# When ScalarE copies the first columns of a group, and where TensorE places its transposes, in the second stage of an attention and feed-forward kernel

## The chip, the cores and the metric

The program runs on one core of a Trainium2 chip. The metric is the device time of one execution in microseconds (us), lower is better. Its engines are TensorE (PE in the views, PEld for its weight loads), VectorE (DVE), ScalarE (ACT), GpSimd (POOL) and SyncE (SP, whose queue starts every DMA). Each works through its own list in program order and waits on semaphores for the others.

## The reference

The kernel computes one layer over 4096 tokens of width 512:

```
q, k, v = x Wq', x Wk', x Wv'          16 heads of 128 for q, 4 for k and v
q, k    = elu(rope(q)) + 1, elu(rope(k)) + 1
state  += k v',  z += k                 a running sum over the tokens
o       = (q state) / (q z + eps)
x1      = layernorm(x + o Wo')
h       = fwht(x1 * SU_ug) / 64         Walsh-Hadamard transform, 512 wide
h       = silu(h W_gate') * (h W_up')   2048 wide, with scales
out     = layernorm(x1 + fwht(h * SU_dp) W_down' ...)
```

## The kernel before

There are three stages with a barrier between them. The first (0 to about 958 us) makes the numerators and denominators of the attention and leaves them in DRAM. The second (about 958 to 1390 us, `phase_b`) does the division, the product with Wo, the first layer norm and the first Walsh-Hadamard transform, and on the side folds the second transform into W_down. The third does the feed-forward part and the last layer norm. The change lies in the second stage alone.

That stage works on 32 tiles of 128 tokens, in 8 groups of 4; a group (`m`) is 512 tokens. The first and the last group are written out, the six between them are the turns of a loop. Every engine has a function `step(m, j, at)` for the tile `n = 4m + j`, and the list of an engine is these steps in order. In this document "step j" is the step of tile j of a group (j from 0 to 3). In step j:

- TensorE multiplies the numerators of tile j with Wo: 16 heads, three matmuls each (`oh` and `ol` are the upper and the lower part of the numerators, `woh` and `wol` those of the weights), 48 matmuls into one PSUM bank (L678). Behind one of the heads it puts the four transposes (L645) of the tile before, which wait for `x1_ready`. In step 1 it also does the four matmuls of `fold` (L663, L664), and in step 3 the eight of `transform` (L654, L655), the Hadamard product of the group before, which wait for `xs_lo`.
- ScalarE makes `oh` for the next tile (`upper`, L705, which waits until the product before last is done), and `columns` (L712) copies the transposed tile before out of PSUM into a quarter of `xs`. In step 2 it also empties the fold (`fo`, L733) and makes the upper part of the transform's input (`xsh`, L719); in step 3 it empties the transform (`evict`, L740) and makes `fh` (L725).
- VectorE adds the residual to the product of the tile before (L777), takes its statistics (L779 to L784), makes `ol` for the next tile (`lower`, L820, which waits for `oh`), normalizes (L788, which waits for GpSimd's `rstd` and gives `x1_ready`), and divides the tile after next (L816). In steps 1 and 2 it adds the two halves of the transform's butterflies (L799, L800): in step 1 it reads `xs` of the group before, in step 2 it writes `xc`. In step 3 it makes `xsl` (L811, which gives `xs_lo`) and `fl` (L837).
- GpSimd computes `rstd` (L866) for each tile, and in steps 0 and 1 the ten passes of the fold's butterflies (L875, L883, L884), which stand between the `rstd` of step 0 and that of step 1, and behind the latter.

`columns` of tile 0 overwrites the first quarter of `xs`, so it waits until VectorE has read `xs` of the group before (`bf_step`, L800 in step 1). `butterflies` in the next group's step 1 waits for all four copies (`tr_free`), and the transposes wait until the copy before last has emptied their PSUM bank.

Below, T0 to T3 are the starts of the first transpose in steps 0 to 3 of a group, and X the start of the first matmul of `transform` in its step 3.

Of the kernel before, what the change touches and what calls it, by code (L numbers as in the profile page):

```python
# [22 lines left out]
NCH = MT // CH  # L23
# [527 lines left out]
def phase_b(nc, x, wo, su, consts, wd, sd, wsd, num_d, den_d, rden_d, x1_d, x2_d, wd_d):  # L551
# [4 lines left out]
    with ctx:  # L556
# [59 lines left out]
        def heads(a, i):  # L616
            return a[:, i * (H // WP):(i + 1) * (H // WP)].rearrange("p h n -> p (h n)")

        def flat(a):
            return a.rearrange("p c t -> p (c t)")  # L620
# [8 lines left out]
        def steps(eng, step):  # L629
            for j in range(NCH):  # L630
                step(0, j, j)
            with eng.Fori(1, NM - 1) as m:
                for j in range(NCH):
                    step(m, j, NCH + j)
            for j in range(NCH):
                step(NM - 1, j, NC - NCH + j)

        @block.tensor
        def _(pe):
            def transposes(s, n, at):  # L640
                pe.wait_ge(x1_ready, n + 1)
                if at >= 2:
                    pe.wait_ge(tr_free, n - 1)
                for c in range(DC):
                    last = nc.tensor.transpose(pt[s][:, c, :], x1[s][:, c * P:(c + 1) * P], identb[:, :])  # L645
                last.then_inc(tr_done, 1)

            def transform(mt, first):
                pe.wait_ge(xs_lo, mt + 1)
                pe.wait_ge(f_w, mt + 1)  # L650
                if not first:
                    pe.wait_ge(had_free, mt * DC)
                for c in range(DC):
                    nc.tensor.matmul(ph[c][:, :], hadr[:, :], xsh[:, c, :], start=True, stop=False)  # L654
                    last = nc.tensor.matmul(ph[c][:, :], hadr[:, :], xsl[:, c, :], start=False, stop=True)  # L655
                    last.then_inc(had_done, 1)

            def fold(q):
                pe.wait_ge(f_lo, q + 1)
                pe.wait_ge(had_free, q * DC)  # L660
                for i in range(2):
                    b = slice(i * FB // 2, (i + 1) * FB // 2)
                    nc.tensor.matmul(ph[i][:, :], hadr[:, :], flat(fh[:, b]), start=True, stop=False)  # L663
                    last = nc.tensor.matmul(ph[i][:, :], hadr[:, :], flat(fl[:, b]), start=False, stop=True)  # L664
                last.then_inc(f_mm, 1)

            def step(m, j, at):
                n = m * NCH + j
                s = j % 2
                pe.wait_ge(o_lo, n + 1)  # L670
                if at >= 2:
                    pe.wait_ge(r_done, n - 1)
                k = 0
                for h in range(H):
                    if at == 0 and h % (H // WP) == 0:
                        pe.wait_ge(w_lo, h // (H // WP) + 1)
                    for a, b in ((oh, woh), (oh, wol), (ol, woh)):
                        last = nc.tensor.matmul(py[s][:, :], a[s][:, h, :], b[:, h, :], start=(k == 0), stop=(k == 3 * H - 1))  # L678
                        k += 1
                    if h == 9 and at >= 1:  # L680
                        transposes(1 - s, n - 1, at - 1)
                    if h == 12 and j == 1 and at >= NCH:
                        fold(m - 1)
                    if h == 12 and j == 3 and at >= NCH:
                        transform(m - 1, False)
                last.then_inc(y_done, 1)

            pe.wait_ge(mat_in, 32)
            pe.wait_ge(had_ready, 1)
            steps(pe, step)  # L690
            transposes(1, NC - 1, NC - 1)
            fold(NM - 1)
            transform(NM - 1, False)

        @block.scalar
        def _(act):
            def weights_hi(i):
                act.wait_ge(w_in[i % 2], 16 * (i // 2) + 16)
                nc.scalar.activation(heads(woh, i), flat(stage[i % 2][:]), ACT.Copy).then_inc(w_hi, 1)

            def upper(s, n, at):
                act.wait_ge(o_done, n + 1)
                if at >= 2:
                    act.wait_ge(y_done, n - 1)
                nc.scalar.activation(flat(oh[s][:]), flat(nt[s][:]), ACT.Copy).then_inc(o_hi, 1)  # L705

            def columns(s, j, n, stage1):
                act.wait_ge(tr_done, n + 1)
                if stage1 is not None:
                    act.wait_ge(bf_step, stage1)  # L710
                for c in range(DC):
                    last = nc.scalar.activation(xs[:, c, j * CH:(j + 1) * CH], pt[s][:, c, :], ACT.Copy,  # L712
                                                scale=suc[:, c:c + 1])
                last.then_inc(tr_free, 1)

            def split(mt):
                act.wait_ge(bf_step, mt * 4 + 4)
                act.wait_ge(had_done, mt * DC)
                nc.scalar.activation(flat(xsh[:]), flat(xc[:]), ACT.Copy).then_inc(xs_hi, 1)  # L719

            def fold_hi(q):
                act.wait_ge(f_step, q * 10 + 10)
                if not isinstance(q, int) or q:
                    act.wait_ge(f_mm, q)
                nc.scalar.activation(flat(fh[:]), flat(fb[:]), ACT.Copy).then_inc(f_hi, 1)  # L725

            def fold_out(q):
                act.wait_ge(f_mm, q + 1)
                if not isinstance(q, int) or q:
                    act.wait_ge(f_out, q * 16)  # L730
                for b in range(FB):
                    c = b % (FB // 2) * QC
                    last = nc.scalar.activation(fo[:, b, :], ph[b // (FB // 2)][:, c:c + QC], ACT.Copy, scale=sdc[:, b:b + 1])  # L733
                last.then_inc(f_w, 1)

            def evict(mt):
                act.wait_ge(x2_out, mt * 16)
                for c in range(DC):
                    act.wait_ge(had_done, mt * DC + c + 1)
                    nc.scalar.activation(x2[:, c, :], ph[c][:, :], ACT.Copy, scale=float(D) ** -0.5).then_inc(had_free, 1)  # L740

            def step(m, j, at):
                n = m * NCH + j
                s = j % 2
                if at + 1 < NC:
                    upper(1 - s, n + 1, at + 1)
                if at >= 1:
                    columns(1 - s, (j - 1) % NCH, n - 1, m * 4 - 2 if j == 1 and at >= NCH else None)
                if j == 2 and at >= NCH:
                    fold_out(m - 1)  # L750
                    split(m - 1)
                if j == 3 and at >= NCH:
                    evict(m - 1)
                if j == 3:
                    fold_hi(m)

            for i in range(WP):
                weights_hi(i)
                if i == 1:
                    upper(0, 0, 0)  # L760
            act.wait_ge(sc_in, 48)
            act.wait_ge(sd_ready, 1)
            steps(act, step)
            columns(1, NCH - 1, NC - 1, None)
            fold_out(NM - 1)
            split(NM - 1)
            evict(NM - 1)
# [789 lines left out]
```

## Time and profile before

| what | value |
| --- | --- |
| time, median of 3 runs | 2422.27 us (2419.99 to 2424.67) |
| profiled execution: its time, its span | 2421.18 us, 2419.3 us |
| TensorE busy over the span | 2264.1 us, 94% |
| VectorE, ScalarE, GpSimd busy | 76%, 53%, 46% |
| second stage, 958 to 1375 us: TensorE, VectorE busy | 392.86 us, 318.27 us of 417.00 us |

The profiled execution lies within the range of the timed runs. TensorE is busy through most of all three stages, so what the second stage can lose is the time in which TensorE waits there. Its waits in 958 to 1375 us are two kinds only: one of 30.5 us for VectorE's first `ol`, and 22 waits at the transposes for VectorE's L788, 23.8 us together, the longest 5.0 us.

### The profile page before, as it was taken

How to read it: one execution, taken by the hardware profiler on the slowest of the kernel's cores; microseconds unless marked ns; L12 is line 12 of the kernel's file. 1: busy time of each engine (PE TensorE's matmuls, PEld its weight loads, DVE VectorE, ACT ScalarE, POOL GpSimd, SP SyncE). 2: the span in 40 equal slices, each digit the busy share in tenths (PEclk: the TensorE clock that was granted, in tenths of full speed). 3: DMA queues.
4: the chain of work that ended last, by engine and by line, in shares of the span. 5: the costliest groups of instructions: out<-in, count | busy, mean ns of one | idle time of the engine just before them, and what ended most of it. 6: DMA issues, size and time to landing. Idle time of an engine off the chain costs nothing. (4 is left out here: it accounts for less than half of the span.)

```text
span 2419.3 us, 32843 instructions
## 1 busy us (share of the span) xinstructions
PE 2264.1 (94%) x10209; PEld 1824.7 (75%) x10209; DVE 1847.6 (76%) x2450; ACT 1277.2 (53%) x2281; POOL 1114.4 (46%) x999
## 2 busy tenths in 40 slices
PE   6999999999999994999999759999999999999997
PEld 5777878787778772777777548778877887788886
DVE  6877786868777775688788567877888788878876
ACT  5667676767676663233443344455444544454542
POOL 4667676867677771654435232421333034303310
PEclk9999999999999997999999879999999999999999
DMA  4011120101010105766777252223222323222312
GB/s 148 33 67 47 53 70 31 65 35 70 35 70 35 65 36 200 270 240 222 259 249 263 61 191 66 66 68 116 82 90 91 109 83 101 83 83 79 105 57 88
DMA packets 132588, 252.81 MB, mean 104 GB/s; under 512 B 44304, under 2 KB 45200, under 8 KB 122768
## 3 DMA queue, kind: packets, MB, share of 16 engines
q1 hardware_dynamic: 132496, 251.66, 30.7%
q8 instruction: 48, 0.79, 0.1%
q14 instruction: 44, 0.36, 0.0%
HBM read 188.18 MB, written 63.44 MB: 104 GB/s over the span
## 5 line engine op out<-in xcount | busy, mean ns | idle before, releaser
L1107 PE MATMUL pc<-xch,wch 128*128 128x512 f32 x896 | 352.7, 394 | 40.9 <-ACT u L1210 15.1
L1107 PE MATMUL pc<-xcl,wch 128*128 128x512 f32 x896 | 350.4, 391 | 0.0
L1107 PE MATMUL pc<-xch,wcl 128*128 128x512 f32 x896 | 350.3, 391 | 0.0
L1388 POOL TENSOR_TENSOR wcs<-wcr 128x256 f32<-128x256 f32 x64 | 67.4, 1053 | 583.3 <-DVE wcl L1257 555.5
L472 POOL TENSOR_TENSOR tb<-tb,sinb 128x512 f32<-128x512 f32 x160 | 224.3, 1402 | 94.4 <-ACT tb L338 93.3
L1107 PEld LDWEIGHTS pc<-xch,wch 128*128 128x128 f32 x896 | 169.2, 189 | 85.2 <-ACT u L1210 22.0
L678 PE MATMUL py<-woh,oh 128*128 128x512 f32 x512 | 204.2, 399 | 30.5 <-DVE ol L820 30.5
L255 PE MATMUL pj<-xh,wqh 128*128 128x512 f32 x512 | 203.3, 397 | 3.9 <-DVE Kf L416 2.2
L1120 PE MATMUL pc<-wdh,hh 128*128 128x512 f32 x512 | 200.4, 391 | 4.7 <-DVE hl L1367 2.9
L475 POOL TENSOR_TENSOR Ql<-tb,Qh 128x512 fp32r<-128x512 f32 x128 | 170.5, 1334 | 68.7 <-ACT Qh L347 68.7
L678 PE MATMUL py<-woh,ol 128*128 128x512 f32 x512 | 201.0, 393 | 0.0
L678 PE MATMUL py<-wol,oh 128*128 128x512 f32 x512 | 200.7, 392 | 0.0
L255 PE MATMUL pj<-xh,wql 128*128 128x512 f32 x512 | 200.2, 391 | 0.0
L255 PE MATMUL pj<-xl,wqh 128*128 128x512 f32 x512 | 200.1, 391 | 0.0
L1120 PE MATMUL pc<-wdl,hh 128*128 128x512 f32 x512 | 199.4, 389 | 0.0
L1120 PE MATMUL pc<-wdh,hl 128*128 128x512 f32 x512 | 199.3, 389 | 0.0
L1107 PEld LDWEIGHTS pc<-xch,wcl 128*128 128x128 f32 x896 | 169.2, 189 | 35.3
L1107 PEld LDWEIGHTS pc<-xcl,wch 128*128 128x128 f32 x896 | 169.2, 189 | 34.4
L404 DVE TENSOR_TENSOR pj<-pj,cosb 128x512 f32<-128x512 f32 x160 | 111.2, 695 | 72.7 <-ACT tb L338 71.8
L337 ACT ACTIVATE tb<-pj 64x512 f32<-64x512 f32 x160 | 95.4, 596 | 119.1 <-PE pj L255 115.1
L482 POOL TENSOR_SCALAR_AFFINE_SELECT Ah<-Ah 128x512 fp32r<-128x512 f32 x128 | 98.3, 768 | 113.2 <-DVE Al L445 112.2
L712 ACT ACTIVATE xs<-pt,suc 128x128 f32<-128x128 f32 x128 | 36.7, 370 | 205.6 <-PE pt L645 111.8
(176 smaller groups left out, 5983.2 us busy)
## 6 DMA issues: line engine op xcount, KB each, us to landing
num_scratch<-no SPq DMA_DIRECT2D x128, 256.0 KB, 2.4
nt<-num_scratch SPq DMA_DIRECT2D x32, 1024.0 KB, 5.4
rb<-rden_scratch SPq DMA_DIRECT2D x32, 1024.0 KB, 6.5
wdr<-wd_scratch SPq DMA_DIRECT2D x128, 256.0 KB, 3.3
wcr<-in_wg SPq DMA_DIRECT2D x64, 256.0 KB, 2.8
wcr<-in_wu SPq DMA_DIRECT2D x64, 256.0 KB, 3.1
xst<-in_xT SPq DMA_DIRECT2D x34, 256.0 KB, 3.7
xr<-in_x SPq DMA_DIRECT2D x32, 256.0 KB, 5.6
```

Of the source, the lines that this page charges most:

```text
L255: last = nc.tensor.matmul(bank[:, :], w[:, b, :], x[:, b, :], start=(k == 0), stop=(k == 11))
L337: nc.scalar.activation(tb[c][0:64, :], bank[64:128, :], ACT.Copy)
L404: nc.vector.tensor_tensor(bank[:, :], bank[:, :], cosb[:, :], ALU.mult).then_inc(cos_done, 1)
L472: nc.gpsimd.tensor_tensor(tb[c][:, :], tb[c][:, :], sinb[:, :], ALU.mult).then_inc(sin_done, 1)
L475: nc.gpsimd.tensor_tensor(Ql[g % 2][:, c, :], (tb[c] if c else Kf)[:, :], f32(Qh[g % 2][:, c, :]), ALU.subtract).then_inc(lo_done, 1)
L482: ins = nc.gpsimd.affine_select(out=a[:, :, :], in_=a[:, :, :], compare_op=ALU.is_ge, fill=0.0, base=0, pattern=[[0, G], [1, CH]], channel ...
L678: last = nc.tensor.matmul(py[s][:, :], a[s][:, h, :], b[:, h, :], start=(k == 0), stop=(k == 3 * H - 1))
L712: last = nc.scalar.activation(xs[:, c, j * CH:(j + 1) * CH], pt[s][:, c, :], ACT.Copy, scale=suc[:, c:c + 1])
L1107: last = nc.tensor.matmul(bank[:, :], a[n % 2][:, w, c, :], b[:, i, c, :], start=(start and k == 0), stop=(k == 5), skip_group_check=True)
L1120: last = nc.tensor.matmul(result_banks(k)[t][:, :], a[k % HS][:, tok], b[k % 2][:, :], start=(f == 0 and i == 0), stop=(f == FB - 1 and i ...
L1388: nc.gpsimd.tensor_tensor(sum_w(1), raw_w(n, "u0"), raw_w(n, "u1"), ALU.add).then_inc(w_sum, 1)
```

## The change

Three edits. TensorE's transposes go from behind the tenth head (h == 9) to behind the thirteenth (h == 12); in step 1 the fold then follows them at once. The transform of step 3 goes from behind the thirteenth head to behind the fifteenth (h == 14). And ScalarE's copy of a group's first tile goes from step 1 to step 2, behind `upper` of the next tile; the group m = 0 keeps it in step 1. The line numbers of TensorE and ScalarE's helpers stay, those of VectorE, GpSimd and SyncE grow by 3.

```
                     if h == 9 and at >= 1:              ->  if h == 12 and at >= 1:
                         transposes(1 - s, n - 1, at - 1)
                     if h == 12 and j == 1 and at >= NCH:
                         fold(m - 1)
                     if h == 12 and j == 3 and at >= NCH: ->  if h == 14 and j == 3 and at >= NCH:
                         transform(m - 1, False)
...
                 if at + 1 < NC:
                     upper(1 - s, n + 1, at + 1)
-                if at >= 1:
-                    columns(1 - s, (j - 1) % NCH, n - 1, m * 4 - 2 if j == 1 and at >= NCH else None)
+
+                if j == 2 and at >= NCH:
+                    columns(s, 0, n - 2, m * 4 - 2)
+                if at >= 1 and (j != 1 or at == 1):
+                    columns(1 - s, (j - 1) % NCH, n - 1, None)
                 if j == 2 and at >= NCH:
                     fold_out(m - 1)
                     split(m - 1)
```

ScalarE's list in steps 1 and 2 of the loop, as a difference (`oh1` is the upper part for tile 3, `pt0` holds the transposed tile 0, `pt1` tile 1; what a row waits for stands behind it):

```order
 L705 ACTIVATE oh0<-nt0 128x2048 [waits y_done]
+L702 REGISTER_ALU
+L705 ACTIVATE oh1<-nt1 128x2048 [waits y_done,o_done]
 L710 REGISTER_ALU [waits tr_done]
 L712 ACTIVATE xs<-pt0,suc 128x128 [waits bf_step]
 L712 ACTIVATE xs<-pt0,suc 128x128 x3
-L702 REGISTER_ALU
-L705 ACTIVATE oh1<-nt1 128x2048 [waits y_done,o_done]
 L712 ACTIVATE xs<-pt1,suc 128x128 [waits tr_done]
 L712 ACTIVATE xs<-pt1,suc 128x128 x3
```

The upper part for tile 3 now stands ahead of the copy that waits for `bf_step`, and both copies stand one behind the other.

TensorE's list at the end of step 3 in the loop, before (`ph3` is the last bank of the transform, `py1` the product of tile 3, three rows to a head):

```order
L655 MATMUL ph3<-xsl,hadr 128x512
L678 MATMUL py1<-woh,oh1 128x512
L678 MATMUL py1<-wol,oh1 128x512
L678 MATMUL py1<-woh,ol1 128x512
...
L632 REGISTER_ALU
L632 COMPARE_AND_BRANCH
```

and after, from the transposes of tile 2 (`pt0`) on:

```order
L645 MATMUL pt0<-identb,x10 128x128 x4
L678 MATMUL py1<-woh,oh1 128x512
L678 MATMUL py1<-wol,oh1 128x512
L678 MATMUL py1<-woh,ol1 128x512
...
L654 MATMUL ph0<-xsh,hadr 128x512
...
L655 MATMUL ph3<-xsl,hadr 128x512
L678 MATMUL py1<-woh,oh1 128x512
L678 MATMUL py1<-wol,oh1 128x512
L678 MATMUL py1<-woh,ol1 128x512
L632 REGISTER_ALU
L632 COMPARE_AND_BRANCH
```

Before, nine matmuls stood between transposes and transform and nine behind it; now six stand between them and three behind.

## Rows read from the trace of the kernel before

**Rows 1.** Busy time in one stretch, second stage, one turn of the loop.
```profile
1143.10:1194.20 51.10, 48.92 (x222) 39.49 (x221) 40.76 (x35) 20.06 (x44) 24.11 (x14) 1.00 0.71 246
```
**Rows 2.** Timeline of PE: T1, T2, T3, X, the next T0 and T1.
```profile
1134.52 0.66 PE L645 MATMUL pt<-identb,x 128*128 128x128 f32 x4 [0.85 <-DVE x L788]
...
1148.03 0.66 PE L645 MATMUL pt<-identb,x 128*128 128x128 f32 x4 [1.04 <-DVE x L788]
...
1159.60 0.66 PE L645 MATMUL pt<-identb,x 128*128 128x128 f32 x4
...
1162.17 0.39 PE L654 MATMUL ph<-xsh,hadr 128*128 128x512 f32 x1
...
1173.27 0.32 PE L645 MATMUL pt<-identb,x 128*128 128x128 f32 x1 [0.28 <-DVE x L788]
...
1185.68 0.55 PE L645 MATMUL pt<-identb,x 128*128 128x128 f32 x3 [0.85 <-DVE x L788]
```
**Rows 3.** Timeline of PE, one step without a wait, from transposes to transposes.
```profile
1008.43 0.60 PE L645 MATMUL pt<-identb,x 128*128 128x128 f32 x4
...
1009.10 0.40 PE L678 MATMUL py<-wol,oh 128*128 128x512 f32 x1
...
1019.80 0.62 PE L645 MATMUL pt<-identb,x 128*128 128x128 f32 x4
```
**Rows 4.** Timeline of ACT, steps 1 and 2 of a turn.
```profile
1142.24 1.15 ACT L712 ACTIVATE xs<-pt,suc 128x128 f32<-128x128 f32 x4 [13.42 <-DVE xb L800]
1143.26 1.93 ACT L705 ACTIVATE oh<-nt 128x2048 fp32r<-128x2048 f32 x1
1148.72 1.15 ACT L712 ACTIVATE xs<-pt,suc 128x128 f32<-128x128 f32 x4 [3.54 <-PE pt L645]
```
**Rows 5.** Timeline of DVE, steps 2 and 3 of a turn.
```profile
1145.22 2.29 DVE L820 TENSOR_TENSOR ol<-nt,oh 128x2048 fp32r<-128x2048 f32 x1 [1.16 <-ACT oh L705]
1147.43 0.54 DVE L788 TENSOR_SCALAR x<-x,mv,rstd 128x512 f32<-128x512 f32 x1
...
1156.79 2.29 DVE L820 TENSOR_TENSOR ol<-nt,oh 128x2048 fp32r<-128x2048 f32 x1 [2.01 <-ACT oh L705]
...
1159.45 2.29 DVE L811 TENSOR_TENSOR xsl<-xc,xsh 128x2048 fp32r<-128x2048 f32 x1
```
**Rows 6.** Timeline of POOL, rstd of steps 0, 1 and 2 of a turn.
```profile
1117.87 2.56 POOL L866 TENSOR_TENSOR rstd<-ve,neghalf 128x1 f32<-128x1 f32 x1 [13.63 <-DVE ve L784]
...
1132.38 0.55 POOL L866 TENSOR_TENSOR rstd<-ve,neghalf 128x1 f32<-128x1 f32 x1
...
1144.14 0.55 POOL L866 TENSOR_TENSOR rstd<-ve,neghalf 128x1 f32<-128x1 f32 x1 [3.02 <-DVE ve L784]
```
**Rows 7.** Timeline of DVE, group 0, step 3, and step 0 behind it.
```profile
1003.84 2.29 DVE L820 TENSOR_TENSOR ol<-nt,oh 128x2048 fp32r<-128x2048 f32 x1
1006.57 0.55 DVE L788 TENSOR_SCALAR x<-x,mv,rstd 128x512 f32<-128x512 f32 x1 [0.44 <-POOL rstd L866]
...
1011.20 1.23 DVE L837 TENSOR_TENSOR fl<-fb,fh 128x1024 fp32r<-128x1024 f32 x1 [1.88 <-ACT fh L725]
1013.50 0.69 DVE L777 TENSOR_TENSOR x<-py,xr 128x512 f32<-128x512 f32 x1 [1.08 <-PE py L678]
```
**Rows 8.** Timeline of PE: first transposes of the stage, and two waits of stage one.
```profile
983.84 1.12 PE L645 MATMUL pt<-identb,x 128*128 128x128 f32 x4 [5.00 <-DVE x L788]
...
988.19 0.40 PE L678 MATMUL py<-woh,oh 128*128 128x512 f32 x1
...
60.53 0.30 PE L291 MATMUL pst<-Vh,Kth 128*128 128x128 f32 x1 [3.07 <-DVE Sl L450]
61.17 0.39 PE L255 MATMUL pj<-xl,wqh 128*128 128x512 f32 x1
...
20.57 0.50 PE L255 MATMUL pj<-xh,wqh 128*128 128x512 f32 x1 [2.18 <-DVE Kf L416]
...
21.93 0.63 PE L255 MATMUL pj<-xh,wql 128*128 128x512 f32 x1
```

More of the change, by code:

```diff
@@ L679, in step @@
                         k += 1
-                    if h == 9 and at >= 1:
+                    if h == 12 and at >= 1:
                         transposes(1 - s, n - 1, at - 1)
@@ L683, in step @@
                         fold(m - 1)
-                    if h == 12 and j == 3 and at >= NCH:
+                    if h == 14 and j == 3 and at >= NCH:
                         transform(m - 1, False)
@@ L746, in step @@
                     upper(1 - s, n + 1, at + 1)
-                if at >= 1:
-                    columns(1 - s, (j - 1) % NCH, n - 1, m * 4 - 2 if j == 1 and at >= NCH else None)
+                if j == 2 and at >= NCH:
+                    columns(s, 0, n - 2, m * 4 - 2)
+                if at >= 1 and (j != 1 or at == 1):
+                    columns(1 - s, (j - 1) % NCH, n - 1, None)
                 if j == 2 and at >= NCH:
```

## The prediction

> **What bounds the kernel now.** I read the page first (TensorE 94% busy), then the busy time by stage, then PE's waits in the second stage, then the timelines of PE, DVE, ACT and POOL over one turn of its loop. The reader is to see this. A turn of the loop, one group of four tiles, lasts some 51.1 us, TensorE is busy for 48.92 us of it, VectorE for 40.76, ScalarE for 20.06, and TensorE's clock is granted in full [rows 1]. So no engine but TensorE is near its limit, and TensorE still stands for some 2 us in each turn.
>
> How long a turn would be without waits: from transposes to transposes a step of 48 matmuls and 4 transposes takes 11.37 us (1008.43 to 1019.80), a matmul some 0.228 us (47 of them from 1009.10 to 1019.80) [rows 3]. The fold adds four matmuls (0.91) and the transform eight (1.82), so a turn needs 4 x 11.37 + 2.73 = 48.2 us.
>
> How long it is: X to T1 23.51 us, T1 to T2 13.51, T2 to T3 11.57, T3 to X 2.57, together 51.16 [rows 2]. The 3.0 us between the two are waits at the transposes, each for L788. But the waits alone don't say what their removal is worth, since L788 itself hangs on work that starts from TensorE. I follow that ring instead, link by link.
>
> X to T1: transform, `evict`, `fh`, `fl`, the first sums of the turn, GpSimd's `rstd` of step 0, its fold passes, `rstd` of step 1 (14.51 us from one `rstd` to the other [rows 6]), L788, T1. TensorE itself would get from X to T1 sooner, and waits 0.85 us at T1 [rows 2]. T1 to T2: behind T1's L788 VectorE works without a pause until it needs `oh` of tile 3, and waits 1.16 us for it, because ScalarE made it behind the copy that had waited 13.42 us for `bf_step` [rows 4, 5]. T2 to T3: the copies at 1148.72 follow T2 by 0.69, then ScalarE empties the fold, makes `xsh` and `oh`, for which L820 waits 2.01 us, and L788 and T3 follow [rows 4, 5]. T3 to X: nine matmuls of TensorE; `xsl` ends at 1159.45 + 2.29 = 1161.74, and X at 1162.17 comes later [rows 2, 5].
>
> **The change part by part.**
>
> ScalarE's copy of tile 0. With `oh` of tile 3 ahead of it, `oh` waits for the product of tile 1 alone, which ends 13 matmuls and the transposes behind T1, some 3.5 us, and takes 1.93 us [rows 4]; L820 would want it only 9.5 us behind T1. So the wait of 1.16 us goes, in each of the seven groups that have it. What is late next: `rstd`. In step 2 `rstd` now takes 0.55 us, in step 0, where L820 starts right before it, 2.56 [rows 6]; in group 0, where L820 starts without a wait too, L788 comes 2.73 us behind L820 (1003.84 to 1006.57) and waits 0.44 for `rstd` [rows 7], against 2.21 in step 2 now (1145.22 to 1147.43) [rows 5]. So L820 holds `rstd` up, and 0.52 is given back: 1.16 - 0.52 = 0.64 us a group, T1 to T2 becomes 12.87. TensorE needs 11.37 + 0.91 = 12.28 for it and still waits.
>
> Two pages differ on this hold. Advanced Engine Details and Errata of the Trainium skill (VectorE Performance Modes) has GpSimd and VectorE block each other in VectorE's two-port modes, and its table gives a tensor_tensor no such mode; by that L820 would hold nothing and the gain would be the 1.16 in full. SBUF — State Buffer of the Trainium skill (Who interferes with whom) adds any VectorE instruction with two SBUF inputs, and lets the first to issue keep the shared ports to its end. The 2.56 us against 0.55 agree with the latter.
>
> The copy itself, moved into step 2, is four instructions of 1.15 us together [rows 4]. It can start, as before, when VectorE is done reading (1142.24), some 6 us ahead of the next copies (1148.72), in time that ScalarE idled (3.54) [rows 4]. It costs nothing; were that room gone, it would cost the 1.02 us by which it now holds the next instruction (1142.24 to 1143.26). No DMA hangs on it.
>
> Transposes three heads later. In TensorE's list that is 9 x 0.228 = 2.05 us. Where L788 is what TensorE waits for, T0 to T3 don't move, and the nine matmuls fill the wait or follow sooner behind T. So nothing in X to T1 and T2 to T3 gets shorter: 23.51 and 11.57 stay. T0 is the exception: TensorE reaches it 50 matmuls behind X (8 of transform, 3, 39), 11.39, against L788's 11.10 (X to T0 now, with a wait of 0.28) [rows 2]. It comes 0.3 late, and T1, 11.37 further at 22.8, still waits until 23.51.
>
> Transform behind the fifteenth head. Between T3 and X stand six matmuls instead of nine: 2.57 - 0.68 = 1.89 us by TensorE. Now `xsl` is later: L788 ends 0.06 ahead of T2 (1147.43 + 0.54 to 1148.03), so `xsl`, ending 2.14 behind T3, lets X start at 2.20 [rows 2, 5]. T3 to X gains 2.57 - 2.20 = 0.37 in six groups. In the last group no `ol` follows, `xsl` is early, and the gain is 0.68. The transform's 1.4 us later place in TensorE's own list matters nowhere: ring and tail hang on X, not on the end of step 3.
>
> The turn becomes 23.51 + 12.87 + 11.57 + 2.20 = 50.15, 1.01 shorter.
>
> The first tile. The stage's first transposes wait 5.00 us for L788, and then the clock is at its lower level (the transposes take 1.12 us, and the tenth matmul starts only at 988.19) [rows 8]. L788 depends on loads and doesn't move; with nine more matmuls ahead, the wait is 2.95 and only nine follow: 2.05 gained. Whether the clock still falls is open: after a wait of 3.07 us matmuls stayed at 0.39, the full clock, after one of 2.18 they went to 0.63 [rows 8]. If it holds, nine matmuls take some 2.5 us instead of 4.35 (983.84 to 988.19), 1.8 more; bounds 0 and 1.8. I take 1.8, as 3.07 is the nearer wait. Of this, 0.9 is lost again at once: group 0's `fh` follows the copies behind its last transposes, now 2.05 later in the step, while `fl` has 1.15 us of room (1011.20 + 1.15 against 1013.50, which waits for PE) [rows 7]. First tile: 2.05 + 1.8 - 0.9 = 2.95.
>
> The sum: 2.95 + 7 x 0.64 + 6 x 0.37 + 0.68 = 10.3 us. The profiled execution would go from 2421.18 to 2410.9; it lies 1.1 below the median of 2422.27, so the median would go to 2412. The tail behind the last X and the third stage shift as they are.
>
> **The rivals.**
>
> *The hold doesn't bite.* If `rstd` of step 2 slips in ahead of L820, T1 to T2 gains 1.16 (12.35, still above 12.28): 7 x 0.52 = 3.6 more, 2408.4. For it: `rstd` takes 0.55 in two places of three. Against: there L820 doesn't start with it.
>
> *TensorE binds all of it.* If GpSimd's 14.51 us shrink as well, the ring falls below 48.2 a turn: 3.0 x 7 and the first tile's 3.9, some 25 us, 2397. For it: step 0 ends sooner behind X (2.05 - 0.29 = 1.8 us), and so VectorE's L820 of step 1 comes earlier in this stretch. Against: the same passes on the same two engines remain.
>
> *The clock falls* at the first tile: 1.8 less, 2413.8. Within the forecast's own range.
>
> *GpSimd is held once more* (the other side). That earlier L820 meets another fold pass. If both engines lose, `rstd` of step 1 comes later by one hold, 2.56 - 0.55 = 2.0 us, in seven groups: -10.3 + 14 = +3.8, 2426; at two holds 2440. It makes the kernel slower from 1.5 us a group on. Against: one hold by this L820 is in the 14.51 already, and moves rather than doubles.
>
> *The late transposes come through the ring.* If T2 were TensorE's and not L788's, the 2.05 us would push the copies, `xsh`, `oh`, and T3 by as much and eat the gains of T2 and X, leaving the first tile: 2419, no change. For it: T2's margin is 12.87 to 12.28, only 0.6. Against: below that margin TensorE runs without waits anyway.
>
> **How the numbers follow.** Forecast 2412, its own range with the clock either way 2410 to 2414: 0.62. Hold doesn't bite 0.10, TensorE binds 0.04, held once more 0.10, late transposes come through 0.14. The measurement of this kernel tells a change from none at about 0.2%, 4.8 us: faster means below 2417.4. Forecast and first two rivals give 0.76, and a part of the late transposes' case lies below the line too: faster 0.79. The rest of it and half of the held case: same 0.15. Slower 0.06. The range leaves 2397 and the slower half out: 2406 to 2419.
>
> **What would show it.** Right: L820 of step 2 without a wait for `oh`, its `rstd` at some 2.6, L788 waiting 0.44 for it; T1 to T2 at 12.9; T2 to T3 still 11.6; X 2.2 behind T3 with a wait for L811; T0 without a wait, T1 still with some 0.7 to 0.8; a turn of 50.1 us; the first wait near 2.95 with matmuls at 0.39 behind it. Wrong: a turn of 48.2 or of more than 51.2, `rstd` of step 1 elsewhere than 14.5 us behind that of step 0, or copies that end behind T2.

## The result and the profile after

The changed kernel takes 2413.05 us (median of 5 runs, 2411.36 to 2415.87) against 2422.27 us; the ratio is 0.9962 with a 95% interval of 0.995 to 0.9973, so some 9 us or 0.4% faster. A second set of five runs gave 2412.57 us and 0.996 (0.9946 to 0.9974). The forecast was 2412 us.

The line numbers of VectorE and GpSimd are 3 higher than before (L788 is now L791, L811 L814, L820 L823, L866 L869, and so on). One turn of the loop, busy time in one stretch from T1 to T1 (after the sum in us: PE, PEld, DVE, ACT, POOL, the granted clock, DMA), which answers to [rows 1]:

```profile
1135.62:1185.65 50.03, 49.09 (x220) 39.54 (x220) 41.03 (x35) 20.13 (x42) 25.95 (x15) 1.00 0.73 252
```

TensorE's waits in the second stage, 961 to 1381 us (us in total, times, the longest):

```profile
PE py L678 <- DVE ol L823: 30.4, 1, 30.4
PE pt L645 <- DVE x L791: 14.1, 15, 5.4
PE ph L654 <- DVE xsl L814: 0.9, 6, 0.2
```

The 23.8 us of waits at the transposes are 14.1 now, and a new wait of some 0.15 us stands ahead of each transform. The timeline of PE at T1, T2, T3, X, the next T0 and T1, as in [rows 2]:

```profile
1135.62 0.55 PE L645 MATMUL pt<-identb,x 128*128 128x128 f32 x3 [0.43 <-DVE x L791]
...
1148.46 0.66 PE L645 MATMUL pt<-identb,x 128*128 128x128 f32 x4 [0.36 <-DVE x L791]
...
1160.02 0.66 PE L645 MATMUL pt<-identb,x 128*128 128x128 f32 x4
...
1162.22 0.50 PE L654 MATMUL ph<-xsh,hadr 128*128 128x512 f32 x1 [0.15 <-DVE xsl L814]
...
1173.69 0.49 PE L645 MATMUL pt<-identb,x 128*128 128x128 f32 x3
...
1185.65 0.55 PE L645 MATMUL pt<-identb,x 128*128 128x128 f32 x3 [0.43 <-DVE x L791]
```

T1 to T2 is 12.84 us (13.51 before), T2 to T3 11.56 (11.57), T3 to X 2.20 (2.57), X to T1 23.43 (23.51): a turn of 50.03 us instead of 51.16. Two of the four links carry the change. Why T1 to T2 shrank by 0.67 and not by the whole wait of 1.16 stands in the timeline of VectorE in step 2 (answers to [rows 5]):

```profile
1145.02 0.15 DVE L787 TENSOR_SCALAR ve<-mv 128x1 f32<-128x1 f32 x1
1145.12 2.29 DVE L823 TENSOR_TENSOR ol<-nt,oh 128x2048 fp32r<-128x2048 f32 x1
1147.86 0.55 DVE L791 TENSOR_SCALAR x<-x,mv,rstd 128x512 f32<-128x512 f32 x1 [0.45 <-POOL rstd L869]
```

and in that of GpSimd beside it (to [rows 6]):

```profile
1145.26 2.56 POOL L869 TENSOR_TENSOR rstd<-ve,neghalf 128x1 f32<-128x1 f32 x1 [3.02 <-DVE ve L787]
```

L823 starts 0.10 us behind the start of L787, the last row of the statistics, with no wait for ScalarE; the `rstd` of this step, 0.55 us before, takes 2.56 since it runs beside L823, and L791 waits 0.45 for it. ScalarE's order, in its timeline (to [rows 4]):

```profile
1139.35 1.92 ACT L705 ACTIVATE oh<-nt 128x2048 fp32r<-128x2048 f32 x1 [10.77 <-PE py L678]
1143.35 1.15 ACT L712 ACTIVATE xs<-pt,suc 128x128 f32<-128x128 f32 x4 [2.08 <-DVE xb L803]
1149.15 1.15 ACT L712 ACTIVATE xs<-pt,suc 128x128 f32<-128x128 f32 x4 [4.65 <-PE pt L645]
```

The upper part is ready at 1141.3, 3.9 us before L823 starts; the copy moved (at 1143.35) lies in idle time, and 4.65 us of that are still left behind it.

Spans of single traces say less than these links. The two traces of the changed kernel have spans of 2414.0 and 2409.0 us, and nearly the whole difference lies ahead of the stage's first transposes, which start at 988.69 in one and at 983.85 in the other (983.84 before). From the first transposes of the stage to the last X it takes 382.64 us before, and 373.07 and 373.13 in the two: 9.5 us, about the difference of the medians. Counted from the stage's first product (958.32 before, 961.97 and 958.20 in the two) it is 8.4 and 9.4 us, since the way from there to the first transposes took 25.52 us before and 26.72 and 25.65 in the two.

### The profile page after: what moved, and what is told of

Same layout as the page of the kernel before. It is cut to its first block and busy times, and to the rows that moved or that the text cites. A ratio compares the mean times of both kernels' runs of the same rounds, so it can differ in the third digit from the quotient of the medians.

```text
span 2414.0 us, 32843 instructions
## 1 busy us (share of the span) xinstructions
PE 2266.5 (94%) x10209; PEld 1826.2 (76%) x10209; DVE 1846.6 (76%) x2450; ACT 1277.1 (53%) x2281; POOL 1124.7 (47%) x999
## 5 line engine op out<-in xcount | busy, mean ns | idle before, releaser
L430 DVE TENSOR_TENSOR pr<-tb,zc 128x512 f32<-128x512 f32 x128 | 138.3, 1095 | 1.5 <-PE pj L277 1.5
```

Source lines behind the costliest of these rows:

```text
L430: nc.vector.tensor_tensor(pr[c - 1][:, :], tb[c][:, :], zc[:, :], ALU.mult).then_inc(product, 1)
```

## The experiments

The theory: the turn is a ring of waits that passes through TensorE only at T2 and X, and otherwise through ScalarE, VectorE and GpSimd; each edit is worth what it takes from a link of this ring. The rival: the waits at the transposes are simply TensorE's, and nine more matmuls ahead of them fill them up. Times stand beside the runs of the kernel before on the same chip (2422.4 us for the first four, 2423.41 for the last four). The links below are differences of starts in PE's timeline, in the fourth group. With TensorE's old places, a turn can be 0.1 us off its neighbours: those of ScalarE's edit alone are 50.36 to 50.38 but for the one shown:

| kernel | median us | ratio (95%) | T1 to T2 | T2 to T3 | T3 to X | X to T1 | turn |
| --- | --- | --- | --- | --- | --- | --- | --- |
| before | 2422.27 | 1 | 13.51 | 11.57 | 2.57 | 23.51 | 51.16 |
| changed, second trace | 2412.57 | 0.996 (0.9946 to 0.9974) | 12.84 | 11.57 | 2.19 | 23.43 | 50.03 |
| ScalarE's edit alone | 2416.11 | 0.9975 (0.9966 to 0.9984) | 12.84 | 11.55 | 2.58 | 23.50 | 50.47 |
| TensorE's edits alone | 2417.56 | 0.9981 (0.9971 to 0.999) | 13.51 | 11.55 | 2.20 | 23.44 | 50.70 |
| transform early | 2413.73 | 0.9964 (0.995 to 0.9978) | 12.26 | 11.51 | 2.20 | 24.22 | 50.19 |
| norm first in step 2 | 2409.41 | 0.9948 (0.9934 to 0.9961) | 12.32 | 11.70 | 2.20 | 23.43 | 49.65 |
| norm first in 2 and 3 | 2405.24 | 0.9927 (0.9913 to 0.9941) | 12.32 | 11.38 | 1.82 | 23.31 | 48.83 |
| and GpSimd's order | 2401.25 | 0.9909 (0.9896 to 0.9923) | 12.28 | 11.35 | 1.83 | 22.71 | 48.17 |
| and the first tile | 2396.96 | 0.9894 (0.9879 to 0.9909) | 12.28 | 11.35 | 1.83 | 22.71 | 48.17 |

**The changed kernel again.**

> The changed kernel once more, for a second trace. Theory (a ring of waits through TensorE, ScalarE, VectorE and GpSimd sets the turn): the turn of the second stage's loop is 50.0 us again, with T1 to T2 12.8, T2 to T3 11.6, T3 to X 2.2, X to T1 23.4, while the first stage may begin or end some us earlier or later. Rival (the turn floats with loads or clock): the links differ by more than 0.1 us from the first trace. Time 2411 to 2415.

The links repeat within 0.02 us, while the second stage's first product started 3.8 us earlier and its first transposes 4.8. So a trace prices a link far more finely than the time does.

**ScalarE's edit alone.** The changed kernel with TensorE's two places as before:

```
-                    if h == 12 and at >= 1:
+                    if h == 9 and at >= 1:
-                    if h == 14 and j == 3 and at >= NCH:
+                    if h == 12 and j == 3 and at >= NCH:
```

> ScalarE's copy moved as in the change, TensorE's transposes and transform left behind heads 10 and 13. Theory: the freed upper part alone shortens T1 to T2 from 13.5 to 12.8, T3 to X stays at 2.57, a turn 50.4 to 50.5, the kernel some 5 us faster than before: 2417. Rival (the later place on TensorE is what fills the waits, ScalarE's order matters little): a turn of 51.1, 2422.

T1 to T2 is 12.84, T3 to X 2.58, and the kernel is 6 us faster than before. Step 2 of VectorE looks as in the changed kernel, its L823 without a wait:

```profile
1143.89 2.29 DVE L823 TENSOR_TENSOR ol<-nt,oh 128x2048 fp32r<-128x2048 f32 x1
1146.63 0.55 DVE L791 TENSOR_SCALAR x<-x,mv,rstd 128x512 f32<-128x512 f32 x1 [0.44 <-POOL rstd L869]
```

The rival, for which ScalarE's order matters little, falls here: with TensorE's places as before, the turn shrinks by 0.7 to 0.8 us.

**TensorE's edits alone.** The kernel before with transposes behind head 13 and transform behind head 15:

```
-                    if h == 9 and at >= 1:
+                    if h == 12 and at >= 1:
-                    if h == 12 and j == 3 and at >= NCH:
+                    if h == 14 and j == 3 and at >= NCH:
```

> TensorE's transposes and transform moved as in the change, ScalarE's list as before. Theory: T1 to T2 stays at 13.5, T3 to X falls to 2.2, X to T1 stays, a turn 50.8; with the first tile some 4 us faster than before: 2418. Rival (the nine matmuls fill the waits of 2.2 us a turn at the transposes): a turn of 49, some 13 us faster: 2409.

T1 to T2 stays at 13.51, T3 to X falls to 2.20, and 5 us are gained, not 13. The timeline of DVE in step 2:

```profile
1145.86 2.29 DVE L820 TENSOR_TENSOR ol<-nt,oh 128x2048 fp32r<-128x2048 f32 x1 [1.15 <-ACT oh L705]
```

and that of PE at T1, T2, T3 and X:

```profile
1185.86 0.66 PE L645 MATMUL pt<-identb,x 128*128 128x128 f32 x4 [0.43 <-DVE x L788]
1199.37 0.66 PE L645 MATMUL pt<-identb,x 128*128 128x128 f32 x4 [1.05 <-DVE x L788]
1210.93 0.33 PE L645 MATMUL pt<-identb,x 128*128 128x128 f32 x1
1213.12 0.50 PE L654 MATMUL ph<-xsh,hadr 128*128 128x512 f32 x1 [0.16 <-DVE xsl L811]
```

At T2 TensorE still waits 1.05 us although nine more matmuls stand ahead of it: T2 follows from T1's L788 through VectorE and ScalarE, and the matmuls moved ahead of the transposes are missing behind those of the step before. In this loop, a later place in each step moved no distance between the transposes of two steps.

**The transform early.** The changed kernel with

```
-                    if h == 14 and j == 3 and at >= NCH:
+                    if h == 12 and j == 3 and at >= NCH:
```

> The changed kernel with the transform back behind head 13, so right behind the transposes of step 3. Theory: X still comes 2.2 us behind T3, since it waits for the lower part of its input; TensorE stands 1.8 us there, has nine matmuls instead of three left behind the transform, reaches T0 some 12.8 us behind X and T1 24.1 behind X, where 23.4 would do: a turn 50.7, 4 us slower than the changed kernel: 2417. Rival (an earlier place can only start the transform's followers sooner): a turn of 50.0 or less, 2413 or less.

Half right. The timeline of PE at T3, X, the next T0, T1 and T2:

```profile
1154.61 0.66 PE L645 MATMUL pt<-identb,x 128*128 128x128 f32 x4
1156.81 0.50 PE L654 MATMUL ph<-xsh,hadr 128*128 128x512 f32 x1 [1.54 <-DVE xsl L814]
1169.66 0.60 PE L645 MATMUL pt<-identb,x 128*128 128x128 f32 x4
1181.03 0.60 PE L645 MATMUL pt<-identb,x 128*128 128x128 f32 x4
1193.29 0.60 PE L645 MATMUL pt<-identb,x 128*128 128x128 f32 x4
```

X comes 2.20 us behind T3 and TensorE waits 1.54 there, and X to T1 is 24.22, as expected. But the turn is 50.19, not 50.7, because T1 to T2 fell to TensorE's own 12.26. I had put T1 into the ring; what T2 hangs on is L791 of step 1, which ended 23.5 us behind X (23.4 in the changed kernel), and T1 being 0.8 late delays nothing behind it but TensorE. TensorE's path from X to T2, 24.22 + 12.26 = 36.48, is only 0.2 longer than the ring's 23.43 + 12.84 = 36.27. In the last group, which has no lower part to wait for, X comes 0.35 behind T3 instead of 1.8, which gives 1.5 us back; 0.6 of that is lost again, as the last transform of the stage follows this X by 20.12 us instead of 19.51. So the transform's place behind head 15 is worth some 0.2 us a turn, and nothing that the time can tell. Beside ScalarE's edit alone, this kernel differs only in the place of the transposes, and its T3 to X is 2.20 already, against 2.58: the gain there comes with the later transposes, as fewer matmuls stand between them and the transform.

**Norm first in step 2.** This takes away the hold on `rstd`, by normalizing ahead of the lower part in step 2 (GpSimd's lines are 2 higher again from here on, L869 is L871):

```
-                if at + 1 < NC:
+                if at + 1 < NC and j != 2:
                     lower(1 - s, n + 1)
                 if at >= 1:
                     norm(1 - s, n - 1)
+                if at + 1 < NC and j == 2:
+                    lower(1 - s, n + 1)
```

> The changed kernel with VectorE's normalization (L788 of the kernel before) ahead of the lower part of the next tile in step 2, so that rstd of step 2 meets no 2048-wide pass. Theory (the hold): rstd takes 0.55 us instead of 2.56, T1 to T2 falls from 12.84 to TensorE's own 12.3. But the lower part and the butterflies behind it then end 0.25 us later, and ScalarE's xsh, which waits for them, comes only 0.1 earlier, so T2 to T3 grows to some 12.0: a turn 49.9, 2412. Rival (the hold alone is what the ring lacks): T2 to T3 stays 11.57, a turn 49.5, 2409.

The timeline of GpSimd in this kernel, `rstd` of step 2:

```profile
1139.14 0.55 POOL L871 TENSOR_TENSOR rstd<-ve,neghalf 128x1 f32<-128x1 f32 x1 [3.02 <-DVE ve L787]
```

VectorE's timeline, normalization, lower part and the last butterfly of step 2:

```profile
1139.72 0.55 DVE L791 TENSOR_SCALAR x<-x,mv,rstd 128x512 f32<-128x512 f32 x1 [0.66 <-POOL rstd L871]
1140.19 2.28 DVE L823 TENSOR_TENSOR ol<-nt,oh 128x2048 fp32r<-128x2048 f32 x1
...
1145.72 1.22 DVE L803 TENSOR_TENSOR xc<-xb 128x1024 f32<-128x1024 f32 x1
```

and ScalarE's `xsh` behind them:

```profile
1146.97 1.92 ACT L719 ACTIVATE xsh<-xc 128x2048 fp32r<-128x2048 f32 x1
```

TensorE's timeline at T2:

```profile
1141.83 0.60 PE L645 MATMUL pt<-identb,x 128*128 128x128 f32 x4
```

`rstd` is back at 0.55, and T1 to T2 falls by 0.52 to TensorE's own. That this is also the share that the hold had taken back is a coincidence: the edit takes the 2.29 us of the lower part out of the way to T2 as well, L791 ends at 1140.27, T2 comes at 1141.83 without a wait, and so TensorE sets the 12.32. The experiment shows the hold by `rstd`, and does not price it alone. T2 to T3 grows by 0.13 only: `xsh` does start just as the butterflies end (1145.72 + 1.22), but it and the upper part behind it ran in 1.92 and 1.90 us instead of 2.07 and 2.06 (in the changed kernel `xsh` starts before the row ahead of it has ended, so part of its 2.07 is overlap). So the turn lies between the two expectations, 49.65, and so does the kernel's 2409.4.

**Norm first in steps 2 and 3.** In step 3 too VectorE normalizes, then makes `xsl`, and only then the lower part of the next tile:

```
-                if at + 1 < NC:
+                if at + 1 < NC and j < 2:
                     lower(1 - s, n + 1)
                 if at >= 1:
                     norm(1 - s, n - 1)
                 if j == 3 and at >= NCH:
                     columns_lo(m - 1)
+                if at + 1 < NC and j >= 2:
+                    lower(1 - s, n + 1)
```

> As e4, and in step 3 too VectorE normalizes first, then makes the lower part of the transform's input, and only then the lower part of the next tile, which waits for ScalarE. Theory: T3 and X no longer hang on ScalarE's upper part; T1 to T2 12.3, T2 to T3 11.4, T3 to X 1.83, all TensorE's own, X to T1 stays 23.4 (GpSimd's passes): a turn 48.9, some 8 us faster than the changed kernel: 2405. Rival (VectorE's work is only put off, the next turn's sums come late): X to T1 grows by 1 us, 2412.

T1 to T2, T2 to T3 and T3 to X are all TensorE's own. Only X to T1 still holds a wait, 0.44 us at T1, in the timeline of PE at T3, X, T0 and T1:

```profile
1151.80 0.60 PE L645 MATMUL pt<-identb,x 128*128 128x128 f32 x4
1153.62 0.39 PE L654 MATMUL ph<-xsh,hadr 128*128 128x512 f32 x1
1164.96 0.60 PE L645 MATMUL pt<-identb,x 128*128 128x128 f32 x4
1176.93 0.66 PE L645 MATMUL pt<-identb,x 128*128 128x128 f32 x4 [0.44 <-DVE x L791]
```

So of the 11.57 us of T2 to T3 and the 2.20 of T3 to X, what lay above TensorE's own time came from the lower part, which stood ahead of L791 and L814 with its wait for ScalarE's upper part.

**GpSimd's order.** The same with the second pair of fold passes behind `rstd` of step 1:

```
-                if j < 2:
-                    sums(m, 2 * j)
-                    sums(m, 2 * j + 1)
+                if j == 0:
+                    sums(m, 0)
+                if j == 1:
+                    sums(m, 1)
+                    sums(m, 2)
+                    sums(m, 3)
```

> As e5, and GpSimd does the second pair of fold passes behind rstd of step 1 instead of ahead of it. Theory: rstd of step 1 comes some 2.4 us sooner, X to T1 falls to TensorE's own 22.8, nothing but TensorE is left in the ring: a turn 48.3, 2401. Rival (the passes put off hold rstd of step 2 or VectorE's butterflies): T1 to T2 grows above 12.3 by 0.6 or more and the turn stays at 48.9, 2405.

The timeline of GpSimd from `rstd` of step 0 to `rstd` of step 1:

```profile
1160.25 2.56 POOL L871 TENSOR_TENSOR rstd<-ve,neghalf 128x1 f32<-128x1 f32 x1 [13.83 <-DVE ve L787]
1162.79 2.71 POOL L880 TENSOR_TENSOR fb<-fa,scb 128x512 f32<-128x512 f32 x2
1165.58 3.24 POOL L888 TENSOR_TENSOR fa<-fb 128x512 f32<-128x512 f32 x1
1168.77 1.30 POOL L889 TENSOR_TENSOR fa<-fb 128x512 f32<-128x512 f32 x1
1170.03 2.60 POOL L871 TENSOR_TENSOR rstd<-ve,neghalf 128x1 f32<-128x1 f32 x1
```

The two are 9.78 us apart instead of 14.3, X to T1 is 22.71, and no wait is left in the turns of the loop: 48.17 us, where the prediction had worked out 48.2 for a turn without waits.

**The first tile.** The same with the stage's first transposes behind the sixteenth head:

```
-                    if h == 12 and at >= 1:
+                    if h == (15 if at == 1 else 12) and at >= 1:
```

> As e6, with the first transposes of the stage behind the sixteenth head (all others behind the thirteenth). Theory: L788 of the first tile doesn't move, so nine more matmuls are done ahead of it: the wait falls from 3 to 4 us to 1 to 2, group 0 ends 2.05 us earlier, and 1.3 more if the clock stays at its upper level: 2399 or 2397.5. Rival (loads set group 0): the gain is lost at the divisions of tiles 3 and 4, 2401.

The timeline of PE at the first transposes of the stage, in this kernel:

```profile
983.41 0.66 PE L645 MATMUL pt<-identb,x 128*128 128x128 f32 x4 [0.24 <-DVE x L791]
983.82 0.47 PE L678 MATMUL py<-woh,oh 128*128 128x512 f32 x1
984.13 0.39 PE L678 MATMUL py<-wol,oh 128*128 128x512 f32 x1
```

and in the kernel with GpSimd's order, where they stand behind the thirteenth head:

```profile
984.56 1.12 PE L645 MATMUL pt<-identb,x 128*128 128x128 f32 x4 [2.56 <-DVE x L791]
985.33 0.78 PE L678 MATMUL py<-woh,oh 128*128 128x512 f32 x1
985.90 0.63 PE L678 MATMUL py<-wol,oh 128*128 128x512 f32 x1
```

A wait of 0.24 us is left, less than the 1 to 2 expected, since with GpSimd's order it was 2.56 and not 3 to 4 (below); and the clock stays at its upper level. From the first transposes to the second it takes 9.41 us instead of 12.93: 2.05 of that are the nine matmuls that now stand ahead of the first, and the other 1.5 the clock's. The kernel is 4.3 us faster, 2396.96 us. This version is 16 us faster than the changed kernel and 1.1% faster than the one before.

## Why the prediction was right, and where not

**The ring.** The four links were forecast at 23.51, 12.87, 11.57 and 2.20 us and are 23.43, 12.84, 11.56 and 2.20; the turn at 50.15 and is 50.03. Each edit alone moved the link it was forecast to move, and no other by more than some 0.1 us.

**ScalarE's copy** gained 0.67 us a group where 0.64 was forecast, and the hold behind it came as worked out: `rstd` at 2.56, L791 waiting 0.45. The statement of the Trainium skill's SBUF — State Buffer page (Who interferes with whom), that a VectorE instruction with two SBUF inputs contends with a GpSimd instruction that reads SBUF, agrees with this 2.56 against the 0.55 of the experiment that took L823 away from beside it.

**The later transposes** shortened none of the ways to T0, T1, T2 and T3, as forecast, and T0 became TensorE's own (11.47 behind X, forecast 11.39). T1's wait is 0.43 where 0.7 to 0.8 was expected: from T0 to T1 TensorE takes 11.53 us instead of 11.37, T0 comes 0.08 later than forecast and T1 0.08 earlier. **T3 to X** gained 0.37 a turn and 0.69 in the last group; in the turns X now waits for L814, as forecast. The prediction books this under the transform's new place, but the two places make it together, and beside ScalarE's edit the transposes' place alone brings it (the transform early); that six matmuls rather than none stand ahead of the transform is worth 0.16 a turn and acts behind X.

**The first tile** is the step that missed. I took 1.8 us from a clock that would hold, because a wait of 3.07 us in the first stage had been followed by matmuls at full clock. The wait was 3.82 and 3.20 us in the two traces, not 2.95, and the clock fell both times; the timeline of PE in the first trace:

```profile
988.69 1.11 PE L645 MATMUL pt<-identb,x 128*128 128x128 f32 x4 [3.82 <-DVE x L791]
989.45 0.78 PE L678 MATMUL py<-woh,oh 128*128 128x512 f32 x1
```

From the first to the second transposes it took 12.99 us against 13.24, so the clock gave 0.25 and not 1.8: a step at the upper level takes 11.37, and the lower one still costs 1.6 here. How long the wait is hangs on when L788 comes, and that scatters: from the stage's first product to the first transposes it is 26.72 us in one trace of the changed kernel and 25.65 in the other.

**The sum** came out near in part by luck, because the miss was made up elsewhere. From the stage's first transposes to the last X, 10.3 us were forecast and 9.57 measured. Up to T1 of the first looped group (at 1032.18 before, 1035.77 after) 1.26 of them were gained, 0.25 by the clock and 1.01 by the places, where 1.8 and 1.15 were forecast. The six turns to T1 of the last group (1338.96 and 1335.72) gained 6.83, where 6 x 1.01 = 6.06 were: the first of them is 1.36 shorter, since T1 of its group was TensorE's own there and came later than L791 asked, and the others are 1.02 to 1.15 shorter rather than 1.01. The last group gained 1.48, where 0.64 + 0.68 = 1.32 were.

**The rivals.** The hold did bite. GpSimd was not held once more: the earlier L823 lands on another fold pass, and the two `rstd` are 14.32 us apart (14.51 before). The late transposes did not come through the ring, as T2 still waits 0.36 us for L791. That TensorE binds all of it did not happen in this change, but it does once VectorE's order in steps 2 and 3 and GpSimd's order are changed too.

## What to carry to other kernels

Where a wait sits on the busiest engine, its length is not its worth: follow the waited-for instruction back until the ring closes, and price an edit by the link it shortens. An instruction that waits for something far away should not stand in an in-order list ahead of one that others are waiting for. Shifting work from behind a wait to ahead of it on the same engine in every turn of a loop moved no distance between the waits here, and helped only at the loop's ends and where another path starts from a place that came nearer, as X did to T3.

## What the runs showed of the hardware

- TensorE's clock fell to its lower level (1.2 GHz; granted 0.50 from 989.5 to 991.5 us in the changed kernel) at the stage's first transposes in every trace but that of the last experiment, behind waits of 2.21 to 5.00 us. Behind the shortest, 2.21 us (the transform early), and behind one of 2.65 (TensorE's edits alone) the transposes and first matmuls still ran at the upper level, and the fall came 1.4 and 1.0 us behind the end of the wait. The clock stayed at the upper level (2.4 GHz, granted 1.00) behind a wait of 3.07 in the first stage [rows 8] and of 0.24 in the last experiment. The length of the wait alone does not order these; what else decides was not tried.
- GpSimd's `rstd`, one element wide, takes 0.55 us alone and 2.56 to 2.60 where a 2048-wide VectorE pass with two inputs in SBUF starts at about the same time. VectorE is held too: its L823 of step 1, now starting while a GpSimd fold pass runs, takes 2.50 us instead of 2.29.
- With the same first stage in all kernels here, the second stage's first product starts anywhere from 957.85 to 961.97 us, and its first transposes from 982.86 to 988.69.
